# Kept attention rows fetched by indirect DMA from the indices of the top-k search

**Profiler page.** The page is one execution under the profiler, slowest core; times in us unless marked ns, Lnnn a source line. Parts: engine busy times, 40 slices in busy tenths (PEclk is TensorE's granted clock), DMA queues, the critical chain, the costliest instruction groups (busy, mean ns, idle before and its releaser), DMA issues.

```text
span 2567.5 us, 46758 instructions
## 1 busy us (share of the span) xinstructions
PE 2234.4 (87%) x16830; PEld 1285.4 (50%) x16830; DVE 1726.3 (67%) x3462; ACT 1250.2 (49%) x1850; POOL 1622.5 (63%) x1834
## 2 busy tenths in 40 slices
PE   8757899999999999999999999999999999996863
PEld 5424545555555555545555555555555555554542
DVE  1675677667777776777776667777767777765563
ACT  6312554555555545555555545555555455554420
POOL 2155676666666667776666666677777666640767
PEclk9868999999999999999999999999999999998987
DMA  9204511111111101111111111101111111112542
GB/s 218 61 21 139 163 44 44 43 43 43 43 43 43 30 18 38 42 42 42 42 41 41 41 41 40 32 26 26 32 38 38 38 38 38 38 33 47 116 99 55
DMA packets 139156, 134.72 MB, mean 52 GB/s; under 512 B 16829, under 2 KB 133929, under 8 KB 137190
## 3 DMA queue, kind: packets, MB, share of 16 engines
q1 hardware_dynamic: 123494, 123.43, 19.0%
q0 software_dynamic: 15616, 10.69, 1.7%
HBM read 100.91 MB, written 42.07 MB: 56 GB/s over the span
## 4 chain that ended last, share of the span: by engine, by line
PE 62%; DVE 14%; ACT 12%; issue 4%; POOL 1%; DMA 1%; DVEq 0%; POOLq 0%; ACTq 0%; SPq 0%
PE ps L998 6%; DVE nmax L1590 6%; PE ps L926 5%; PE ps L1013 5%; PE ps L1007 5%; PE ps L914 4%; PE ps L879 4%; PE ps L980 4%; PE ps L945 4%; PE ps L861 3%; PE ps L894 3%; PE ps L989 2%; ACT ff L1319 2%; PE ps L996 2%; PE ps L955 2%
## 5 line engine op out<-in xcount | busy, mean ns | idle before, releaser
L768 POOL TENSOR_SCALAR pick<-kept_iota,place 125x150 f32<-125x150 f32 x1488 | 1324.8, 909 | 81.6 <-PE ps L879 81.6
L798 POOL DMA_INDIRECT slots<-rows,slot x90 | 109.6, 1218 | 618.2 <-DVE slot L1867 545.0
L1590 DVE TENSOR_REDUCE nmax<-ps 100x4 f32<-100x1500 f32 x192 | 328.9, 1713 | 30.3 <-PE ps L894 26.8
L1279 ACT ACTIVATE probt<-ps 125x1200 f32<-125x1200 f32 x192 | 224.7, 1170 | 89.3 <-PE ps L917 87.8
L989 PE MATMUL ps<-cen,f1w 128*128 128x375 f32 x512 | 195.6, 505 | 24.6 <-DVE cen L1654 22.5
L894 PE MATMUL ps<-kt,bq 32*100 32x375 f32 x1536 | 175.0, 525 | 39.3 <-DVE nmax L1590 38.6
L914 PE MATMUL ps<-bq,kt 32*125 32x300 f32 x1536 | 160.8, 490 | 43.1 <-ACT probt L1279 24.5
L1319 ACT ACTIVATE ff<-ps,vec 128x750 f32<-128x750 f32 x128 | 112.9, 882 | 148.0 <-PE ps L989 147.9
L827 POOL DMA_INDIRECT out<-pick,xc x128 | 130.2, 1017 | 72.7 <-issue 36.7
L998 PE MATMUL ps<-ff,f2c 128*128 128x375 f32 x512 | 171.7, 477 | 0.0
L989 PEld LDWEIGHTS ps<-cen,f1w 128*128 128x128 f32 x512 | 91.1, 193 | 122.1 <-DVE cen L1654 42.3
(11 more groups left out here) (312 smaller groups left out, 4504.6 us busy)
## 6 DMA issues: line engine op xcount, KB each, us to landing
spread<-place_scratch SPq DMA_DIRECT2D x64, 585.9 KB
spread<-place_scratch SPq DMA_DIRECT2D x64, 293.0 KB
slots<-empty SPq DMA_DIRECT2D x8, 1950.0 KB, 21.2
probt<-slots SPq DMA_DIRECT2D x16, 975.0 KB
p_xin<-in_x SPq DMA_DIRECT2D x32, 336.0 KB
xin<-in_x SPq DMA_DIRECT2D x32, 336.0 KB
out<-rows SPq DMA_DIRECT2D x32, 187.5 KB
out<-pick,xc POOLq DMA_INDIRECT x128, 3.0
```

The lines of the kernel that those rows point to most:

```text
L768: last = pool.tensor_scalar(pick[:, c, KTOP * h:KTOP * h + KTOP], kept_iota[0:LC, :], place[:, c, h:h + 1], None, ALU.is_equal)
L1279: act.activation(probt[:, c, :, :], ps[0:LC, 0:NP, 0:PQ], ACT.Exp).then_inc(sA["prob_ready"], 1)
L1590: dve.tensor_reduce(nmax[:, n, m, :], ps[0:QC, 0:NP, 0:LH], AX.X, ALU.max, negate=True)\
```

**Old kernel.**

| | before |
|---|---|
| time, median of 3 | 2564.14 us (2558.99 to 2566.06) |
| profiled execution, its own time | 2569.2 us |
| its span | 2567.5 us |
| TensorE matmul busy | 2234.4 us, 87% |
| TensorE weight load busy | 1285.4 us, 50% |
| VectorE busy | 1726.3 us, 67% |
| ScalarE busy | 1250.2 us, 49% |
| GpSimd busy | 1622.5 us, 63% |
| granted TensorE clock, mean | 0.954 |
| longest chain of waits, shares | PE 62%, DVE 14%, ACT 12%, issue 4% |
| period of one turn (from one score maximum at 1190.73 us to the same one of the next turn at 1259.30 us) | 68.57 us |

**Task.**

```python
def _L0_tok_ref(x, q_w, q_b, k_w, k_b, v_w, v_b, o_w, o_b, ln1_g, ln1_b, f1_w, f1_b, f2_w, f2_b, ln2_g, ln2_b, conv_w, conv_b):
    k_top = max(1, int(L * TOP_FRAC))                      # 150 of 750
    q = split_heads(x @ q_w + q_b)                         # 8 heads of 16
    k = split_heads(x @ k_w + k_b)
    v = split_heads(x @ v_w + v_b)
    _, top_idx = jax.lax.top_k(jnp.sum(q * q, axis=-1), k_top)
    mask = zeros(B, H, L).at[bi, hi, top_idx].set(True)
    q = q * mask[..., None]
    probs = softmax(einsum('bhld,bhmd->bhlm', q, k) * scale)
    attn = einsum('bhlm,bhmd->bhld', probs, v)
    attn_out = attn @ o_w + o_b
    h1 = _layernorm(x + attn_out, ln1_g, ln1_b)
    ff = relu(h1 @ f1_w + f1_b) @ f2_w + f2_b
    h2 = _layernorm(h1 + ff, ln2_g, ln2_b)
    # conv of width 3 over h2 + attn_out, relu, max over token pairs
```

**Modification.** The search also takes the index of each maximum (MAX_INDEX8), so that no rank, no store of it to DRAM and no load from there is left. The 300 indices of a head pair are turned once into 3 columns of 100 (`place_found`). For each clip GpSimd issues 12 indirect DMAs of 100 rows of x (512 bytes a row), one turn ahead. TensorE turns these rows with 12 transposes, ScalarE copies them out of PSUM in two pieces, and the query projection is done for the kept rows alone; the values are projected by themselves, with 128 columns where there were 256, and the gather is gone. The one-hots of the spread are made from the indices by comparing an iota with one index per partition: 8 instructions of 750 columns on VectorE and 4 on GpSimd. The order of work in a turn is changed on TensorE, ScalarE and VectorE too.

```diff
+        def join_found(dve, ids, joined, done):
+
+            dve.tensor_copy(joined[:, 0:KTOP], ids[:, 0:KTOP]).then_inc(done, 1)
+            dve.tensor_copy(joined[:, KTOP:2 * KTOP - QC], ids[:, 0:KTOP - QC]).then_inc(done, 1)
+
+        def place_found(dve, g, bank, step, done):
+
+            n = GC * NP
+            at = slice(n * g, n * g + n)
+            turned = ps[0:QC, bank, 0:NM * 128].rearrange("p (m q s) -> p m q s", m=NM, s=2)
+            dve.tensor_copy(ids_f[:, 0, at], turned[:, 0, :, 0]).then_inc(step, 1)
+            dve.tensor_copy(ids_f[:, 2, at], turned[:, 2, :, 1]).then_inc(step, 1)
+            dve.tensor_scalar(ids_f[:, 1, at], turned[:, 1, :, 0], half_mask[0:QC, 1, 0, 0:1], None, ALU.mult).then_inc(step, 1)
+            dve.wait_ge(step, 3)
+            dve.scalar_tensor_tensor(out=ids_f[:, 1, at], in0=turned[:, 1, :, 1], scalar=half_mask[0:QC, 1, 0, 1:2],
+                                     in1=ids_f[:, 1, at], op0=ALU.mult, op1=ALU.add).then_inc(step, 1)
+            dve.wait_ge(step, 4)
+            base = clip_base[:, GC * g:GC * g + GC, :].rearrange("p b j -> p (b j)")
+            dve.tensor_tensor(ids_u[:, :, at], ids_f[:, :, at], base[:, None, :].broadcast_to([QC, NM, n]), ALU.add)\
+               .then_inc(done, 1)
...
-                sp.wait_ge(s_p16, 1)
-                sp.dma_start(place_d[0:128, :], rank16[:, :]).then_inc(s_ps, 16)
-                sp.wait_ge(s_ps, 16)
...
-                                        ident[:, :])
+                pe.wait_ge(s_k[0], 2)
+                for m in range(NM):
+                    at = (0, QC, KTOP - QC)[m]
+                    last = pe.transpose(ps[0:QC, 0, 128 * m:128 * m + 128], found2[:, at:at + QC], ident[:, :])
                 last.then_inc(s_t, 1)
             @block.scalar
@@ -470,12 +477,7 @@
...
+                def index(i):
+                    dve.wait_ge(s_m[0], i + 1)
+                    dve.max_index(found[:, 8 * i:8 * i + 8], top8[:, :], work[:, :]).then_inc(s_f[0], 1)
+
                 def remove(i):
-                    dve.wait_ge(s_m[0], i + 1)
                     dve.match_replace(work[:, :], top8[:, :], work[:, :], -1.0).then_inc(s_r[0], 1)
-                for i in range(FULL):
+                for i in range(ROUNDS):
                     find(i)
-                    remove(i)
-                find(FULL)
-                dve.wait_ge(s_m[0], FULL + 1)
-                dve.memset(top8[:, KTOP % 8:8], -1.0).then_inc(s_m[0], 1)
-                dve.wait_ge(s_m[0], FULL + 2)
-                dve.match_replace(work[:, :], top8[:, :], work[:, :], -1.0).then_inc(s_r[0], 1)
-                dve.wait_ge(s_r[0], FULL + 1)
-                dve.tensor_scalar(mask[:, :], work[:, :], 0.0, None, ALU.is_lt).then_inc(s_k[0], 1)
-                dve.wait_ge(s_k[0], 1)
-                dve.tensor_tensor_scan(count[:, :], mask[:, :], mask[:, :], 0.0, ALU.add, ALU.max).then_inc(s_k[0], 1)
-                dve.wait_ge(s_k[0], 2)
-                dve.tensor_tensor(rank[:, :], count[:, :], mask[:, :], ALU.mult).then_inc(s_k[0], 1)
-                dve.wait_ge(s_k[0], 3)
-                dve.tensor_copy(rank16[:, :], rank[:, :]).then_inc(s_p16, 1)
+                    index(i)
+                    if i < ROUNDS - 1:
+                        remove(i)
+                dve.wait_ge(s_f[0], ROUNDS)
+                join_found(dve, found[:, :], found2[:, :], s_k[0])
+                dve.wait_ge(s_t, 1)
+                place_found(dve, 0, 0, s_i[0], s_tc)
+                dve.wait_ge(s_tc, 1)
...
-            def load_places(a):
-
-                if later(a):
-                    sp.wait_ge(sA["spread_done"], a)
-                for m, p, end, h in runs:
-                    src = place_d[bass.ds(H * a, H), :].rearrange("(j h) l -> h j l", h=2)[h:h + 1]
-                    sp.dma_start(spread[p:end, m, :, :], src.broadcast_to([end - p, NP, L]))\
-                      .then_inc(sA["place_loaded"], 16)
...
-            def picks(a):
+            def gather_rows(a):
+
+                pool.wait_ge(sA["rows_known"], a + 1)
+                if later(a):
+                    pool.wait_ge(sA["kept_turned"], 2 * a)
+                if not isinstance(a, int):
+                    pool.sem_inc(sA["pool_seen"], 1)
+                for j in range(NP):
+                    for m in range(NM):
+                        pool.indirect_dma_start(out=xk[:, j, m, :], out_offset=None, in_=x_rows,
+                                                in_offset=bass.IndirectOffsetOnAxis(ap=now_u[:, m, j:j + 1], axis=0),
+                                                bounds_check=B * L - 1, oob_is_err=False).then_inc(sA["kept_loaded"], 16)
+
+            def spread_last(a):
                 pool.wait_ge(sA["place_ready"], a + 1)
                 if later(a):
-                    pool.wait_ge(sA["gathered"], a)
+                    pool.wait_ge(sA["spread_done"], a)
                 if not isinstance(a, int):
                     pool.sem_inc(sA["pool_seen"], 1)
-                for c in range(NL):
-                    for h in range(H):
-                        last = pool.tensor_scalar(pick[:, c, KTOP * h:KTOP * h + KTOP], kept_iota[0:LC, :],
-                                                  place[:, c, h:h + 1], None, ALU.is_equal)
-                    last.then_inc(sA["pick_ready"], 1)
+                for j in range(NP):
+                    last = pool.tensor_scalar(spread[:, NM - 1, j, :], tok_iota[:, :], now_f[:, NM - 1, j:j + 1], None,
+                                              ALU.is_equal)
+                last.then_inc(sA["spread_ready"], 1)
...
-                    picks(a + 1)
+                    gather_rows(a + 1)
+                if a is not None:
+                    spread_last(a)
...
-            def queries_values(a):
+            def kept_rows(a, half):
+
+                if half == 0:
+                    pe.wait_ge(sA["kept_loaded"], 16 * NP * NM * (a + 1))
+                    pe.wait_ge(sA["xt_ready"], a + 1)
+                else:
+                    pe.wait_ge(sA["kept_copied"], 2 * a + 1)
+                for k in range(2):
+                    for m in range(NM):
+                        last = pe.transpose(ps[:, k, QC * m:QC * m + QC], xk[:, 2 * half + k, m, :], ident[0:QC, 0:QC])
+                last.then_inc(sA["kept_turned"], 1)
+
+            def values(a):
                 pe.wait_ge(sA["mean_ready"], a + 1)
+                pe.wait_ge(sA["kt_ready"], a + 1)
                 flat = xc[:, :, :].rearrange("p n l -> p (n l)")
                 for c in range(NL):
-                    if c == 4:
-                        pe.wait_ge(sA["kt_ready"], a + 1)
-                    last = pe.matmul(ps[0:LC, c // 2, 256 * (c % 2):256 * (c % 2) + 256],
-                                     flat[:, LC * c:LC * c + LC], wqv[:, :], start=True, stop=True)
-                last.then_inc(sA["qv_done"], 1)
-                pe.matmul(ps[:, 3, 0:1], wq, xmean[:, 0:1], start=True, stop=True)
-                pe.matmul(ps[:, 3, 1:2], wv, xmean[:, 0:1], start=True, stop=True).then_inc(sA["means_done"], 1)
+                    last = pe.matmul(ps[0:LC, 2 + c // 4, 128 * (c % 4):128 * (c % 4) + 128],
+                                     flat[:, LC * c:LC * c + LC], wv, start=True, stop=True)
+                last.then_inc(sA["v_done"], 1)
+
+            def queries(a):
+                pe.wait_ge(sA["kept_copied"], 2 * a + 2)
+                pe.wait_ge(sA["mean_ready"], a + 1)
+                pe.matmul(ps[:, 1, 0:1], wv, xmean[:, 0:1], start=True, stop=True).then_inc(sA["means_done"], 1)
+                for j in range(NP):
+                    last = pe.matmul(ps[32 * j:32 * j + 32, 0, 0:PQ], wq[:, 32 * j:32 * j + 32], xk_t[:, j, :],
+                                     start=True, stop=True, skip_group_check=True)
+                last.then_inc(sA["q_done"], 1)
             def mean_out(a):
                 pe.wait_ge(sA["mv_ready"], a + 1)
-                pe.wait_ge(sA["qb_ready"], a + 1)
-                pe.matmul(ps[:, 3, 2:3], wo[:, :], mv[:, 0:1], start=True, stop=True).then_inc(sA["mo_done"], 1)
-
-            def gather(a):
-
-                pe.wait_ge(sA["q_ready"], a + 1)
-                pe.wait_ge(sA["v_ready"], a + 1)
-                for c in range(NL):
-                    pe.wait_ge(sA["pick_ready"], NL * a + c + 1 if later(a) else NL)
-                    for j in range(NP):
-                        last = pe.matmul(ps[32 * j:32 * j + 32, 0, 0:PQ], qtok[:, c, 32 * j:32 * j + 32],
-                                         pick[:, c, PQ * j:PQ * j + PQ], start=(c == 0), stop=(c == NL - 1),
-                                         skip_group_check=True)
-                last.then_inc(sA["gathered"], 1)
+                pe.matmul(ps[:, 1, 2:3], wo[:, :], mv[:, 0:1], start=True, stop=True).then_inc(sA["mo_done"], 1)
             def scores(a, r):
@@ -887,6 +878,7 @@
                 if r == 0:
```

(187 more changed lines are left out.)

93 lines of the change are left out of this document (29 added, 64 removed).

**After the run.** Slower: a run takes 6.5% more time than it did.

The changed kernel takes 2728.4 us (median of 4, 2724.23 to 2744.08) where the kernel before takes 2565.1 us: 1.0651 times as long, with a 95% interval of 1.0604 to 1.0699. It is 163 us slower; a gain of 56 us was forecast.

What follows compares the result with a forecast made beforehand. The prediction took TensorE to bound the turns. From 2564 us, 71 us off the turns and 22 us added at the start gave 2515 us; a few us less contention made it 2508 us, between 2455 and 2560 us.

Steps and rivals of the forecast that it cites:

- TensorE bounds the turn: Middle turns: TensorE is 87% busy and makes up 62% of the chain of waits, so its work sets their length.
- 5.8 us of its work would be traded for 3.8 us: TensorE, each turn: projection and gather go; transposes, half-width value projection and query products come; 2.0 us less.
- the start would be 22 us longer: Kernel start: 14 us more before the first scores, 5.6 us for six late searches in turn 0, a little in turn 1.
- 14 us forecast: Before the first scores: searches add 17.9 us, DMAs about 15; rank work 4.7, one-hots 7.4, projection and gather some 7 go.
- 2.3 us gained in each of three turns: Each of about 31 turns: 2.0 us less on TensorE and about 0.3 us more gain, 71 us in all.
- the fetch would be done in time: GpSimd, each turn: losing 41 us of one-hots, it was expected to finish its DMAs and comparisons in time.
- The sum of these steps: Whole kernel: 2564 us, less 71 us from the turns, plus 22 us at the start, gives 2515 us.
- the range that was given: Whole kernel: between 2455 and 2560 us, around a predicted 2508 us.
- GpSimd loses 41 us of one-hots: GpSimd, each turn: 41 us of one-hot work goes, expected to mean less contention with VectorE.
- a few us more: Whole kernel: less contention of GpSimd with VectorE should gain a few us beyond the 2515 us sum.
- a gain of 0.3 us a turn: Each turn: about 0.3 us gained from the small products and a table load moved ahead of the rectifications.
- hand-overs at the turn's start: Turn's start: ScalarE row copies and comparisons delay keys, centring and first maximum by 2.5 us; 2590 us; slower had 0.11.

**Why the prediction was wrong.**

**The main cause.** Two things that the change did beside fetching the rows cost each middle turn 8.5 us (74.60 us with them, 66.08 us without), more than the 3.7 us that the fetched rows save (69.74 us before). First, GpSimd's four comparisons of 750 columns (2.7 us each) ran while VectorE did the softplus of the state-space block. Five VectorE operations on SBUF there took 0.92 to 1.17 us (0.35 to 0.62 us in the kernel before, 0.35 to 0.55 us with no comparisons on GpSimd), and TensorE waited 3.3 us a turn (1.3 us before) for the small tiles that VectorE makes behind them from the score maxima. Second, the new order on TensorE and ScalarE put the gram product of the state-space block, which has 32 of the array's 128 rows, among other products of few rows, and made TensorE wait 3.6 us a turn for ScalarE in two places (before, no wait for ScalarE came to more than 0.5 us a turn). With the comparisons on VectorE the kernel took 2631 us, with the order put back alone 2633 us, with both 2481 us, for 2728 us with neither and 2565 us before. The 28 turns from the fourth on make 137 us of the 155 us between the profiled executions, the longer start 20 us.

**How it becomes time.** TensorE's granted clock has two levels here, 2.4 GHz and half of it. In the changed kernel TensorE waited 3.2 us for those small tiles in the turn looked at and then ran 10 us of it at half clock; over a turn the half level was granted for 11.6 us in the mean, 2.4 us before. Half of the 9.2 us between them, 4.6 us, is nearly the whole 4.9 us by which the turn grew. What the waits added beside it was about paid for by the 3.3 us saved at the turn's start: with half of its half-clock time taken off, a turn is 68.8 us long after and 68.5 us before (an estimate from these figures). The price of a half is read from the kernel with both causes taken away: turns with no half clock in them took 65.0 us, those with two stretches of 3.4 us took 68.3 us. By the Trainium skill (TensorE: Matmul & The Clock Gate, Terms) the penalty of a throttled time is that time by the share of pulses left out, and the trace agrees, with 3.3 us for 6.8 us. That the clock was not only a sign is shown by filling the wait with useless products. Products of 32 rows cut the wait to 0.6 us and left the half clock at 11.5 us a turn and the turn at 74.60 us; products on the full array cut it to 0.8 us and the half clock to 4.9 us, and the kernel took 2660 us for 2728 us, with more work.

**Step by step.** That TensorE bounds the turn and that 5.8 us of its work would be traded for 3.8 us was right: the new work measures 3.6 us, and the first score maximum came 3.3 us earlier in the turn. That the start would be 22 us longer was about right: the first maximum of all came at 143.6 us for 129.4 us (14 us forecast, 14.3 measured). With 2.3 us gained in each of three turns the fourth should then begin 15 us later; it began 20.1 us later in the changed kernel and 16.9 us later with the two causes away. That the fetch would be done in time was right: among TensorE's waits in the middle turns there is none for the fetched rows, which land 2.7 us after their issue, a turn ahead. The sum of these steps was 2515 us. The kernel without the two causes took 2481 us, and that it lies within the range that was given is in part luck: its turns are 3.7 us shorter and not 2.3 us, of which the work saved (5.8 us for 3.6 us) makes 2.2 us.

The step that failed is the one on the engines beside TensorE: GpSimd loses 41 us of one-hots (0/1 tiles that it made in pieces of 150 columns) a turn, which was read as less contention with VectorE and "a few us more" of gain. GpSimd's busy time did fall, from 63% to 41%, but the contention rose, since the price goes by how wide one GpSimd instruction is: cut to 150 columns the same comparisons kept GpSimd busy for 18 us a turn in the place of 11 us, the VectorE operation looked at fell from 1.12 to 0.62 us, and the kernel took 2634 us for 2728 us. By the Trainium skill (SBUF — State Buffer, Who interferes with whom) a VectorE instruction with two SBUF inputs, or one in a two-port mode, shares a port pair with GpSimd, and a reduction does not. The trace agrees that the reduction is spared: the maximum from PSUM kept its 1.71 us. Of the six two-input operations that VectorE does there three took 1.05 to 1.17 us, one 0.67 us, and two kept 0.55 and 0.54 us, so two SBUF inputs alone do not tell which is hit. The page also has whoever issues first hold the pair for its whole instruction. The measurement decides against that here: narrow comparisons of 0.91 us, back to back, cost a 0.55 us operation only 0.07 us, and by the trace's spans, rough as they are for GpSimd, one wide comparison of 3.47 us had two VectorE operations begin and end inside it.

The second failing step was to book the new order, a table load moved ahead of the rectifications with the small products, as a gain of 0.3 us a turn. It was a loss of 150 us once GpSimd's comparisons were away (2631 us for 2481 us). The gram product's new place alone, behind both halves of the feed-forward's second layer and beside other products of few rows, made 73 us of it: with only that put back the kernel took 2558 us for 2631 us. In the 77 us left TensorE waits 1.8 us a turn for the gelu's output and 1.7 us for the rectified rows, on ScalarE, whose table loads had been moved among them; that the loads' places are the reason is not shown. Nor is 150 us the order's price in every case: with the new order kept and GpSimd's comparisons made ahead of its DMAs, beside the layer norm and the depthwise filter, the kernel took 2547 us, only 66 us more than 2481 us.

The rival that was named, hand-overs at the turn's start, was the right kind in the wrong place: the copies and comparisons there cost nothing, the hand-over in the middle of the turn did.

**What stays open.** What exactly tips the clock, and where the 1.4 us come from by which a turn without the two causes is shorter than the forecast had it. A wait of 0.6 us behind 32-row products left the clock as low as a wait of 3.3 us did; with the comparisons on VectorE it was low for 9.0 us a turn without that wait, but with the same order and the comparisons made earlier on GpSimd only for 2.3 us. Which of ScalarE's moved pieces costs the rest of the order was not tried.

**What to carry to other kernels.**

Work moved to GpSimd is not free because GpSimd has time: look at which VectorE operations run beside it and who waits for them. Keep each GpSimd instruction narrow (94 us here), or place it beside VectorE work that nobody waits for; here the mere swap of GpSimd's two jobs took 181 us off. When a change comes with a new order of work, judge the two apart, and add up the granted clock per turn before looking for a missing microsecond in the instructions.

**What the runs showed of the hardware.**

- GpSimd's comparison of 750 columns took 2.7 us, one of 150 columns 0.91 us. Beside wide ones three of VectorE's 0.55 us operations took 1.05 to 1.17 us, and one up to 1.55 us in the mean with the old order; beside narrow ones they took 0.61 to 0.62 us, though GpSimd was then busy for longer (18 us a turn for 11 us).
- A wide comparison did not keep VectorE out to its end: inside one of 3.47 us two VectorE operations began and ended.
- Filling a TensorE wait with products of 32 rows left the half clock at 11.5 us a turn; filling it with products of 128 rows brought it to 4.9 us and made the kernel 68 us faster.
- The loss by the half clock did not add up over its causes: wide comparisons or the new order alone left 8.7 and 9.0 us of it a turn, both together 11.6 us, neither 2.2 us. So to take away one of them gave 96 or 97 us and both 247 us.
- Indirect DMAs of 100 rows of 512 bytes took 1.07 us each to issue and landed after 2.7 us in the middle turns; in the first turn, beside the DMAs that empty the expert slots, after 8.1 us (medians of 72 and 12).
